# Rotated q and k made by permuting transfers, and the maxima turned with a 128-wide stationary operand

## Chip, cores and metric

One core of a Trainium2 chip runs the whole kernel in one launch. The metric is device time in microseconds (us), the median of three runs. The profile is of one more execution.

## What is computed

One token stream of 2048 tokens, 128 wide, is normalised (xn). An attention branch s and a gate g are made from xn, and the output is x + s * g. Cut to what matters here:

```python
q, k, v = split(xn @ w_qkv.T)            # 16 heads of 64
# rotate_half(x) = concatenate((-x[..., 1::2], x[..., ::2]), axis=-1)
q = q * cos + rotate_half(q) * sin + fenc
k = k * cos + rotate_half(k) * sin + fenc
attn = softmax(q @ k.T * 64 ** -0.5)
s = (attn @ v).reshape(n, 1024) @ w_out.T + b_out
g = silu(ffn(xn))                        # 64 experts, the best 8 of each token, and 2 shared ones
out = x + s * g
```

The rotation reads the odd elements of a head's 64 for its first half (negated) and the even ones for its second. fenc is one 64 x 2048 table that all heads share.

## The kernel before

The gate comes first (some 200 us): four chunks of 512 tokens, each through 20 blocks of hidden width. Then the attention runs over 16 heads. A head has four units of 512 queries, and a unit has eight steps of 256 keys, so a head is 32 steps, numbered 0 to 31 here (`sl` in the code). q, k, v and the probabilities are each held as a high and a low part of 16 bits, so that three products make one accurate product.

In a step PE makes the scores of the step three ahead (`scores`, four products of 512 columns, L547 and L548), the step's 24 products with v (L571 to L574, 64 or 65 columns each), and the step's auxiliary items (`items`, `aux`). Each auxiliary item fills one of three banks of `ps_a`, which DVE empties; PE waits for the bank's last reader. The items are:

- two products for the row maxima of a later unit (`max`, L383), which DVE reduces (L845);
- once a unit, in its step 2, the turn of that unit's 128 x 4 negated maxima into four rows (`turn_max`, L387): the maxima are the stationary operand and the unit matrix moves, both in 32 bits. DVE scales the rows into `max_r`, and two transfers put them into `qm2`;
- for the next head, four chunks of 512 tokens of q and k together (128 rows): `proj` (steps in `PROJ_AT`) and `rot` (`ROT_AT`). `rot` is the same projection with weight columns that the host has permuted. Each is three products of 512 columns (L365 to L367). DVE multiplies the first by cos (L860, to `turn1`) and the second by sin (L864, to `turn2`). POOL then adds fenc (L1066) and the two (L1068), ACT takes the high part (L648), and POOL the low part (L1042). `turn1` and `turn2` have two buffers each, so the cosine product of chunk c waits for the low part of chunk c - 2 (L859);
- four pieces of v, and once a unit the turn of the output (L401) and its product with w_out (L406, 128-wide stationary in 32 bits).

The softmax's exponentials are on ACT. The low parts of the probabilities are made by DVE (L952) in steps 0 to 15 and in the even ones after, one of a step's two, and otherwise by POOL (L1075). PE's score product for the key tile that DVE serves waits for DVE's low part of two steps before (L543). SP issues all transfers in program order, and waits in order too: in step 10 it starts the moves of the next head's q and k (`move`, three groups of six), each behind the low part of its chunk. The order of every engine is written out by hand in its own block; DVE splits the next head's weights into two parts in step 27 (`split_weights`, L834 and L836, 320 columns).

Of the kernel before, what the change touches and what calls it, by code (L numbers as in the profile page):

```python
# [16 lines left out]
P = 128  # L17
# [16 lines left out]
WCOLS = 5 * DH  # L34
# [13 lines left out]
MOVES_MAX = 12  # L48
# [3 lines left out]
PROJ_AT = (0, 3, 7, 9)  # L52
ROT_AT = (1, 5, 8, 11)
# [26 lines left out]
def items(U, s, last):  # L80
# [9 lines left out]
    if not (last and a == 1):  # L90
        for kind, steps in (("proj", PROJ_AT), ("rot", ROT_AT), ("v", V_AT)):
            if sl in steps:
                out.append((kind, steps.index(sl)))
# [8 lines left out]
THIRD = {"v": 2, "turn_max": 5, "proj": 3, "rot": 4, "turn_o": 3, "out_proj": 4}  # L102


def head_items():
    return [(k, c) for c in range(4) for k in ("proj", "rot")] + [("v", i) for i in range(len(V_AT))]
# [8 lines left out]
AP = sum(len(items(U, s, False)) for U in range(1, UNITS + 1) for s in range(STEPS))  # L115


def program(nc, x, w_head, wqkv_all, wf, bf, four, cos, sin, w_out, b_out, rw, rb, w1, b1, w2, b2, sb2,
            expand, eye, out):
    ctx = ExitStack()  # L120
    with ctx:
# [66 lines left out]
        turn2 = sb("turn2", [P, 2, 512], F32)  # L188
        qk_hi = sb("qk_hi", [P, N], F16)
# [14 lines left out]
        max_n = sb("max_n", [P, 2, QT], F32)  # L204
# [40 lines left out]
        v_high = sem("v_high")  # L245
        rope_a, rope_sum, hi_done, lo_done = sem("rope_a"), sem("rope_sum"), sem("hi_done"), sem("lo_done")
        moved_max, moved_rest = sem("moved_max"), sem("moved_rest")
# [10 lines left out]

        def aux_bank(k):

            return ps_a[:, (k + 1) % 3 if k >= 8 else k % 2, :]

        def aux_before(k):

            return k - 2 if k >= 10 else k - 1
# [5 lines left out]
        def _(sp):  # L271
# [19 lines left out]
            sp.wait_ge(gate_done, 4)  # L291

            def move(first, end, a, chunks):
# [3 lines left out]
                for dst, src, p0 in ((qm1[a][0:DH, c], qk_hi, 0), (qm1[a][DH:P, c], qk_lo, 0),  # L297
                                     (km1[a][0:DH, c], qk_hi, DH), (km1[a][DH:P, c], qk_hi, DH)):
                    sp.dma_start(dst, src[p0:p0 + DH, c]).then_inc(moved_max, DMA)
# [12 lines left out]
            def unit(U, g, k, last):  # L312
                qc, hd = U % NQ, U // NQ
                a = hd % 2
                if U == 1:
                    sp.wait_ge(aux_ready, k + AP * g)
                    sp.dma_start(wo_sb[:], w_out[g]).then_inc(wo_loaded, DMA)
                for s in range(STEPS):
                    for it in items(U, s, last):
                        k += 1  # L320
                        if it[0] == "turn_max":
                            max_row(it[1], k + AP * g)
                    if qc == 1 and s == MAX_AT and not (last and a == 1):
                        for first, end in ((0, 2), (2, 3), (3, 4)):
                            move(first, end, 1 - a, 4 * (hd + 1) + 8 * g)
# [5 lines left out]

            sp.wait_ge(lo_done, 4)
            for dst, src, p0 in ((qm1[0][0:DH, :], qk_hi, 0), (qm1[0][DH:P, :], qk_lo, 0),
                                 (km1[0][0:DH, :], qk_hi, DH), (km1[0][DH:P, :], qk_hi, DH)):
                sp.dma_start(dst, src[p0:p0 + DH, :]).then_inc(moved_max, DMA)
# [10 lines left out]
            for g in range(PAIRS - 1):  # L346
                kk = k
                for U in range(1, UNITS + 1):
                    kk = unit(U, g, kk, False)
# [11 lines left out]
        def _(pe):  # L361
# [7 lines left out]
            def aux(it, k, g, hn, wo_count, turned):  # L369
# [4 lines left out]
                if k >= 2:  # L374

                    pe.wait_ge(aux_free, aux_before(k) + AP * g)
                if kind == "max":
                    _, U, qt, kc = it
                    a, qc = (U // NQ) % 2, U % NQ
                    if qc == 0 and qt == 0 and kc == 0:  # L380
                        pe.wait_ge(moved_max, DMA * (4 + MOVES_MAX * (U // NQ)) + 2 * DMA * MOVES_MAX * g)
                    q0 = qc * QC + qt * P
                    last = mm(dst, qm1[a][:, q0:q0 + P], km1[a][:, kc * 512:(kc + 1) * 512], start=True, stop=True)  # L383
                elif kind == "turn_max":
                    U = it[1]
                    pe.wait_ge(max_ready, U + 1 + UNITS * g)
                    last = mm(dst[0:QT, 0:P], max_n[:, U % 2, :], eye_sb[:], start=True, stop=True)  # L387
                elif kind in ("proj", "rot"):
                    if it == ("proj", 0):
                        pe.wait_ge(w_split, hn + 1)  # L390
                    w = slice(0, P) if kind == "proj" else slice(P, 2 * P)
                    t = slice(it[1] * 512, (it[1] + 1) * 512)
                    last = mm3(dst, w_hi[:, w], w_lo[:, w], xh16[:, t], xl16[:, t])
                elif kind == "v":
                    for i in range(VT):
                        t = slice((VT * it[1] + i) * P, (VT * it[1] + i + 1) * P)
                        last = mm3(dst[:, i * DH:(i + 1) * DH], xh16[:, t], xl16[:, t], w_hi[:, 2 * P:], w_lo[:, 2 * P:])
# [4 lines left out]
                else:  # L402
                    pe.wait_ge(aux_free, turned + AP * g)
# [101 lines left out]
            def routed_chunk(t):  # L505

                for j in range(NBR):
# [9 lines left out]
                    if t == NQ - 2 and j % 2 == 1:  # L517
                        if j == 1:
                            pe.wait_ge(gate_done, 2)
                        aux(PRE[j // 2], j // 2, 0, 0, 0, 0)  # L520
# [77 lines left out]
            for k in range(8, len(PRE)):  # L598
# [9 lines left out]
            for g in range(PAIRS - 1):  # L608
                kk = k
                for U in range(1, UNITS + 1):  # L610
                    kk = unit(U, g, kk, False)
# [8 lines left out]
        def _(act):  # L620
# [20 lines left out]
            def high_part(c, hn, first):  # L641

                if c == 0 and not first:

                    act.wait_ge(moved_max, DMA * (4 + MOVES_MAX * (hn - 1)))
# [524 lines left out]
```

## Time and profile before

| | |
|---|---|
| median of three runs | 1466.27 us (1463.72 to 1468.29) |
| the profiled execution | 1465.97 us; its span 1464.1 us |
| busy | PE 96%, DVE 89%, ACT 79%, POOL 76% |
| PE's granted clock, mean | 0.981 |
| attention loop | from about 230 us on |

Busy times are unions of the records. PE and DVE overlap their instructions: a product's record of 0.38 us and a reduction's of 0.69 us are longer than what each adds to a dense stream, so costs are read from one start to the next. The page's two-digit shares and its 40 slices show the same pattern for all heads; one head says it all.

### The profile page before, as it was taken

To read this page: it belongs to the slowest core of one execution; us is meant where nothing else is said; L and a number is where in the kernel's file an instruction comes from. 1 tells how busy PE (TensorE), PEld (TensorE's weight loads), DVE (VectorE), ACT (ScalarE), POOL (GpSimd) and SP (SyncE) were. 2 spreads that over 40 slices of the span, in tenths; PEclk is the share of its full clock that TensorE was granted. 3 is DMA by queue.
4 is the path that set the end of the run, shared out by engine and by line. 5 is a ranking of instruction groups with operands and counts; after the bars stand their busy time and mean duration, and the time that the engine had idled before them with its cause. 6 is when DMAs were issued, how large, how long until landed. Compare 5 with 4: busy or idle time off the path is not lost.

```text
span 1464.1 us, 42177 instructions
## 1 busy us (share of the span) xinstructions
PE 1404.3 (96%) x17712; PEld 915.9 (63%) x17712; DVE 1307.6 (89%) x2323; ACT 1152.2 (79%) x1784; POOL 1107.1 (76%) x978
## 2 busy tenths in 40 slices
PE   7879978999999999999999999999999999999997
PEld 5658734666666666666666666666666666666665
DVE  6859888999999999999999999999999999999894
ACT  3724416988888888988898889888988888888985
POOL 2657644978787868797888778787978787868766
PEclk9989978999999999999999999999999999999998
DMA  6000020202020202010111102020202020201100
GB/s 245 5 0 1 1 48 2 50 2 50 2 52 2 50 2 46 8 42 9 27 26 24 28 4 49 2 49 2 52 2 49 2 51 2 49 2 43 35 2 30
DMA packets 33614, 42.19 MB, mean 29 GB/s; under 512 B 6865, under 2 KB 25969, under 8 KB 32625
## 3 DMA queue, kind: packets, MB, share of 16 engines
q1 hardware_dynamic: 33424, 39.50, 11.1%
q8 instruction: 139, 2.28, 0.7%
q14 instruction: 51, 0.41, 0.1%
HBM read 13.14 MB, written 1.05 MB: 10 GB/s over the span
## 4 chain that ended last, share of the span: by engine, by line
PE 84%; DVE 10%; issue 2%; SPq 1%; ACT 1%; DMA 1%; POOL 1%; DVEq 0%
PE ps_s L547 14%; PE ps_a L383 14%; PE ps_s L548 14%; PE ps_o L571 8%; PE ps_o L574 8%; PE ps_o L573 8%; DVE max_p L845 3%; PE ps_a L365 2%; PE ps_a L367 2%; PE ps_a L366 2%; PE ps_a L406 2%; DVE w_lo L836 1%; PE ps_a L387 1%; PE ps_h L365 1%; PE ps_h L367 1%
## 5 line engine op out<-in xcount | busy, mean ns | idle before, releaser
L1075 POOL TENSOR_TENSOR pl<-pf,ph 128x512 f16<-128x512 f32 x640 | 733.1, 1159 | 258.1 <-ACT pf L712 253.3
L845 DVE TENSOR_REDUCE max_p<-ps_a 128x1 f32<-128x512 f32 x1024 | 695.2, 687 | 70.8 <-PE ps_a L383 44.6
L704 ACT ACTIVATE ph<-ps_s 128x1024 f16<-128x1024 f32 x512 | 526.2, 1028 | 141.8 <-PE ps_s L548 137.1
L571 PE MATMUL ps_o<-v,ph 128*128 128x65 f16 x4096 | 455.4, 192 | 0.6 <-POOL pl L1075 0.5
L573 PE MATMUL ps_o<-v,ph 128*128 128x64 f16 x4096 | 455.4, 193 | 0.0
L574 PE MATMUL ps_o<-v,pl 128*128 128x65 f16 x4096 | 453.9, 192 | 0.0
L571 PEld LDWEIGHTS ps_o<-v,ph 128*128 128x128 f16 x4096 | 380.4, 97 | 89.8 <-issue 14.0
L573 PEld LDWEIGHTS ps_o<-v,ph 128*128 128x128 f16 x4096 | 376.8, 96 | 76.1 <-issue 0.2
L547 PE MATMUL ps_s<-qm,km 128*128 128x512 f16 x1024 | 388.3, 379 | 12.8 <-DVE pl L952 11.5
L383 PE MATMUL ps_a<-km,qm 128*128 128x512 f16 x1024 | 391.9, 385 | 4.9 <-DMA km<-qk_hi 4.9
L548 PE MATMUL ps_s<-qm,km 66*128 66x512 f16 x1024 | 390.4, 381 | 0.0
L574 PEld LDWEIGHTS ps_o<-v,pl 128*128 128x128 f16 x4096 | 378.0, 98 | 0.0
L712 ACT ACTIVATE pf<-ps_s 128x512 f32<-128x512 f32 x640 | 369.2, 602 | 0.0
L952 DVE TENSOR_TENSOR pl<-ps_s,ph 128x512 f16<-128x512 f32 x384 | 262.0, 682 | 6.9 <-ACT ps_s L715 3.4
L715 ACT ACTIVATE ps_s<-ps_s 128x512 f32<-128x512 f32 x384 | 235.2, 613 | 0.0
L383 PEld LDWEIGHTS ps_a<-km,qm 128*128 128x128 f16 x1024 | 100.8, 99 | 138.8 <-DVE max_p L845 13.9
L547 PEld LDWEIGHTS ps_s<-qm,km 128*128 128x128 f16 x1024 | 99.6, 97 | 81.9 <-DVE pl L952 20.2
L1029 POOL TENSOR_TENSOR hid_lo<-hid,hid_hi 128x512 fp32r<-128x512 f32 x80 | 107.4, 1352 | 50.3 <-DVE hid_hi L896 33.9
L548 PEld LDWEIGHTS ps_s<-qm,km 66*128 66x128 f16 x1024 | 98.8, 96 | 59.6 <-issue 0.8
L655 ACT ACTIVATE hid<-ps_h,b_sb 128x512 f32<-128x512 f32 x80 | 55.1, 688 | 83.0 <-PE ps_h L367 80.7
L1068 POOL TENSOR_TENSOR turn<-turn 128x512 f32<-128x512 f32 x60 | 76.1, 1268 | 4.7
L1066 POOL TENSOR_TENSOR turn<-turn,fenc 128x512 f32<-128x512 f32 x60 | 76.3, 1272 | 0.0
(148 smaller groups left out, 1562.3 us busy)
## 6 DMA issues: line engine op xcount, KB each, us to landing
qm<-qk_hi SPq DMA_DIRECT2D x30, 128.0 KB, 2.4
km<-qk_hi SPq DMA_DIRECT2D x30, 128.0 KB, 2.4
qm<-qk_hi SPq DMA_DIRECT2D x60, 64.0 KB, 2.1
km<-qk_hi SPq DMA_DIRECT2D x60, 64.0 KB, 2.1
w_sb<-w SPq DMA_DIRECT2D x2, 1280.0 KB, 7.2
w_in<-w_head SPq DMA_DIRECT2D x16, 160.0 KB, 2.5
qm<-max_r SPq DMA_DIRECT2D x128, 1.0 KB
qm<-qk_lo SPq DMA_DIRECT2D x15, 128.0 KB, 2.4
```

The source lines that it names most:

```text
L383: last = mm(dst, qm1[a][:, q0:q0 + P], km1[a][:, kc * 512:(kc + 1) * 512], start=True, stop=True)
L547: mm(dst, km1[a][:, kt], qm1[a][:, q], start=True, stop=False)
L548: last = mm(dst, km2[a][0:DH + 2, kt], qm2[a][0:DH + 2, q], start=False, stop=True)
L571: mm(dst[:, 0:OW], ph[:, L % 4, c], v_sb[a][:, kt, 0:OW], start=(kt == 0 and qt == 0), stop=False, skip_group_check=True)
L573: mm(dst[:, 0:DH], ph[:, L % 4, c], v_sb[a][:, kt, VW - DH:VW], start=False, stop=False, skip_group_check=True)
L574: last = mm(dst[:, 0:OW], pl[:, L % 4, c], v_sb[a][:, kt, 0:OW], start=False, stop=(kt == NT - 1), skip_group_check=True)
L704: nc.scalar.activation(ph[:, L % 4, :].rearrange("p (i q) -> p i q", i=2), ps_s[:, L % 2, :, :], ACT.Exp, scale=SCALE)\
L712: nc.scalar.activation(pf[:, n % PF, :], ps_s[:, L % 2, i, :], ACT.Exp, scale=SCALE).then_inc(exp_pool, 1)
L715: nc.scalar.activation(ps_s[:, L % 2, 0, :], ps_s[:, L % 2, 0, :], ACT.Exp, scale=SCALE).then_inc(exp_dve, 1)
L845: V.tensor_reduce(max_p[:, U % 2, qt, kc:kc + 1], src, AX.X, ALU.max).then_inc(aux_free, 1)
L952: V.tensor_tensor(pl[:, L % 4, 0:QC], ps_s[:, L % 2, 0, :], ph[:, L % 4, 0:QC], ALU.subtract).then_inc(pl_dve, 1)
L1075: G.tensor_tensor(pl[:, L % 4, c], pf[:, n % PF, :], ph[:, L % 4, c], ALU.subtract).then_inc(pl_pool, 1)
```

## The change

1. The `rot` items are gone. DVE takes both products, cos and sin, from the one bank of `proj`. The sin table is permuted on the host so that the product with sin is made ahead of the permutation. SP then issues four transfers a chunk (`swap`), each of 32 partitions: every second partition of `turn2` to a run of 32 partitions of a new tile `swapped`. POOL adds fenc and `turn1` to `swapped` when all four have landed.
2. The steps move: `PROJ_AT` from (0, 3, 7, 9) to (0, 2, 6, 8). POOL's sums stood one step behind `ROT_AT` (steps 2, 6, 9, 12) and stand now in `ADD_AT` (3, 5, 9, 11). The low parts go from steps 4, 8, 11, 14 to 5, 7, 11, 13, with ACT's high part one step ahead of each.
3. The head's weights shrink from 320 columns to 192, in their load and in DVE's split.
4. `max_n` is 128 columns wide, zero but for the first four, and the turn of the maxima writes 128 rows, of which four are read.
5. The moves' semaphore is split by group, and the first two chunks of maxima wait for the first group, the others for their own. Ahead of the loop, the four chunks come at blocks 1, 5, 9 and 13 of a chunk of the gate, with the sums at 4, 8 and 12 and after the last.

```diff
-WCOLS = 5 * DH
+WCOLS = 3 * DH
-PROJ_AT = (0, 3, 7, 9)
-ROT_AT = (1, 5, 8, 11)
+PROJ_AT = (0, 2, 6, 8)
+ADD_AT = (3, 5, 9, 11)
...
+        swapped = sb("swapped", [P, 2, 512], F32)
...
-        max_n = sb("max_n", [P, 2, QT], F32)
+        max_n = sb("max_n", [P, 2, P], F32)
...
+            def swap(c, consumed):
+
+                sp.wait_ge(aux_free, consumed)
+                for h in range(2):
+                    for odd in range(2):
+                        to, of = h * DH + (1 - odd) * DH // 2, h * DH + odd
+                        sp.dma_start(swapped[to:to + DH // 2, c % 2, :], turn2[of:h * DH + DH:2, c % 2, :]).then_inc(swap_done[c % 2], DMA)
...
+                        elif it[0] == "proj":
+                            swap(it[1], k)
...
-                    last = mm(dst[0:QT, 0:P], max_n[:, U % 2, :], eye_sb[:], start=True, stop=True)
-                elif kind in ("proj", "rot"):
+                    last = mm(dst[:, 0:P], max_n[:, U % 2, :], eye_sb[:], start=True, stop=True)
+                elif kind == "proj":
...
-                    if sl - 2 in ROT_AT and not (last and U // NQ == 1):
-                        high_part(ROT_AT.index(sl - 2), U // NQ + 1 + 2 * g, False)
+                    if sl - 1 in ADD_AT and not (last and U // NQ == 1):
+                        high_part(ADD_AT.index(sl - 1), U // NQ + 1 + 2 * g, False)
...
                     V.scalar_tensor_tensor(out=turn1[:, c % 2, :], in0=src, scalar=rope_scale[:, 0:1],
-                                           in1=cos_sb[:, c * 512:(c + 1) * 512], op0=ALU.mult, op1=ALU.mult).then_inc(aux_free, 1)
-                elif kind == "rot":
-                    c = it[1]
+                                           in1=cos_sb[:, c * 512:(c + 1) * 512], op0=ALU.mult, op1=ALU.mult)
                     V.scalar_tensor_tensor(out=turn2[:, c % 2, :], in0=src, scalar=rope_scale[:, 0:1],
                                            in1=sin_sb[:, c * 512:(c + 1) * 512], op0=ALU.mult, op1=ALU.mult).then_inc(aux_free, 1)
...
-            def rope_add(c, hn, k):
-
-                pool.wait_ge(aux_free, k)
-                G.tensor_tensor(turn2[:, c % 2, :], turn2[:, c % 2, :], fenc[:, c * 512:(c + 1) * 512], ALU.add).then_inc(rope_a, 1)
+            def rope_add(c, hn):
+
+                pool.wait_ge(swap_done[c % 2], 4 * DMA * (2 * hn + c // 2 + 1))
+                G.tensor_tensor(swapped[:, c % 2, :], swapped[:, c % 2, :], fenc[:, c * 512:(c + 1) * 512], ALU.add).then_inc(rope_a, 1)
...
-                    if prep and sl - 1 in ROT_AT:
-                        rope_add(ROT_AT.index(sl - 1), hn, rot_k)
-                    if prep and sl - 3 in ROT_AT:
-                        low_part(ROT_AT.index(sl - 3), hn)
+                    if prep and sl in ADD_AT:
+                        rope_add(ADD_AT.index(sl), hn)
+                    if prep and sl - 2 in ADD_AT:
+                        low_part(ADD_AT.index(sl - 2), hn)
```

On DVE, from step 2 of the first head on (`max_p` is a maximum, `pl` a low part of the probabilities, `max_r` the turned maxima, `turn` the two products), before:

```order
L947 TENSOR_REDUCE max_n<-max_p 128x4
L845 TENSOR_REDUCE max_p<-ps_a 128x1
L952 TENSOR_TENSOR pl<-ps_s,ph 128x512
L845 TENSOR_REDUCE max_p<-ps_a 128x1
L852 TENSOR_SCALAR max_r<-ps_a 4x128
L854 SCALAR_TENSOR_TENSOR max_r<-ps_a,max_r 4x128
L845 TENSOR_REDUCE max_p<-ps_a 128x1
L952 TENSOR_TENSOR pl<-ps_s,ph 128x512
L845 TENSOR_REDUCE max_p<-ps_a 128x1
L860 SCALAR_TENSOR_TENSOR turn<-ps_a,rope_scale,cos_sb 128x512
```

and now:

```order
L967 TENSOR_REDUCE max_n<-max_p 128x4
L866 TENSOR_REDUCE max_p<-ps_a 128x1
L972 TENSOR_TENSOR pl<-ps_s,ph 128x512
L866 TENSOR_REDUCE max_p<-ps_a 128x1
L873 TENSOR_SCALAR max_r<-ps_a 4x128
L875 SCALAR_TENSOR_TENSOR max_r<-ps_a,max_r 4x128
L881 SCALAR_TENSOR_TENSOR turn<-ps_a,rope_scale,cos_sb 128x512
L883 SCALAR_TENSOR_TENSOR turn<-ps_a,rope_scale,sin_sb 128x512
L866 TENSOR_REDUCE max_p<-ps_a 128x1
L972 TENSOR_TENSOR pl<-ps_s,ph 128x512
```

The cosine product that stood in step 3 comes in step 2, and the sine product of the same chunk, which stood in step 5, comes right behind it, both behind the turned maxima.

On POOL, from the first sum of a head to the low part of its chunk 1, before:

```order
L1066 TENSOR_TENSOR turn<-turn,fenc 128x512
L1068 TENSOR_TENSOR turn<-turn 128x512
L1075 TENSOR_TENSOR pl<-pf,ph 128x512 x2
L1042 TENSOR_TENSOR qk_lo<-turn,qk_hi 128x512
L1075 TENSOR_TENSOR pl<-pf,ph 128x512 x2
L1066 TENSOR_TENSOR turn<-turn,fenc 128x512
L1068 TENSOR_TENSOR turn<-turn 128x512
L1075 TENSOR_TENSOR pl<-pf,ph 128x512 x2
L1042 TENSOR_TENSOR qk_lo<-turn,qk_hi 128x512
```

and now:

```order
L1086 TENSOR_TENSOR swapped<-swapped,fenc 128x512
L1088 TENSOR_TENSOR turn<-turn,swapped 128x512
L1095 TENSOR_TENSOR pl<-pf,ph 128x512 x2
L1086 TENSOR_TENSOR swapped<-swapped,fenc 128x512
L1088 TENSOR_TENSOR turn<-turn,swapped 128x512
L1062 TENSOR_TENSOR qk_lo<-turn,qk_hi 128x512
L1095 TENSOR_TENSOR pl<-pf,ph 128x512 x2
L1062 TENSOR_TENSOR qk_lo<-turn,qk_hi 128x512
```

The low part of chunk 0 stood ahead of chunk 1's two sums, two low parts of probabilities before them, and stands now right behind them.

## Rows read from the trace of the kernel before

**Rows 1.** The page's part 4: the chain that ended last, by engine.
```profile
PE 84%; DVE 10%; issue 2%; SPq 1%; ACT 1%; DMA 1%; POOL 1%; DVEq 0%
```

**Rows 2.** Windows (head 7's halves, head 8's second): length, busy us per engine, clock, DMA.
```profile
770.56:810.84 40.28, 40.28 (x539) 25.34 (x536) 38.44 (x68) 34.72 (x55) 34.72 (x31) 1.00 0.15 33
...
810.84:848.71 37.87, 37.66 (x551) 24.96 (x548) 34.63 (x62) 32.10 (x50) 27.50 (x26) 1.00 0.06 15
...
888.99:924.69 35.70, 34.68 (x526) 22.13 (x523) 32.02 (x58) 32.27 (x51) 28.77 (x27) 1.00 0.09 19
```

**Rows 3.** Timeline, PE, a chunk's product of three: start us, us, line, op.
```profile
800.01 0.38 PE L365 MATMUL ps_a<-xh,w_hi 128*128 128x512 f16 x1
...
800.66 0.19 PE L571 MATMUL ps_o<-v,ph 128*128 128x65 f16 x1
```

**Rows 4.** Timeline, PE, the turn of one unit's maxima.
```profile
797.63 0.19 PE L574 MATMUL ps_o<-v,pl 128*128 128x65 f16 x1
...
797.75 0.38 PE L387 MATMUL ps_a<-eye_sb,max_n 128*4 128x128 f32 x2
...
798.06 0.20 PE L571 MATMUL ps_o<-v,ph 128*128 128x65 f16 x1
```

**Rows 5.** Timeline, PE, four products with a 128-wide f32 stationary.
```profile
807.22 1.14 PE L406 MATMUL ps_a<-wo_sb,ot_sb 128*128 128x128 f32 x8
...
808.19 0.19 PE L571 MATMUL ps_o<-v,ph 128*128 128x65 f16 x1
```

**Rows 6.** Groups of instructions, PEld: xcount | busy us, mean ns | idle before.
```profile
L406 PEld LDWEIGHTS ps_a<-wo_sb,ot_sb 128*128 128x128 f32 x256 | 31.9, 196 | 1.6 <-DVE ot_sb L873 1.4
...
L387 PEld LDWEIGHTS ps_a<-eye_sb,max_n 128*4 128x4 f32 x128 | 5.8, 84 | 6.0 <-DVE max_p L845 2.0 <-issue 0.8
```

**Rows 7.** Timeline, DVE, from a rotation product on.
```profile
775.89 0.74 DVE L864 SCALAR_TENSOR_TENSOR turn<-ps_a,rope_scale,sin_sb 128x512 f32<-128x512 f32 x1
...
776.55 0.17 DVE L957 RECIPROCAL o_rec<-o_raw 128x4 f32<-128x4 f32 x1
...
777.37 0.68 DVE L952 TENSOR_TENSOR pl<-ps_s,ph 128x512 f16<-128x512 f32 x1
...
777.97 0.68 DVE L845 TENSOR_REDUCE max_p<-ps_a 128x1 f32<-128x512 f32 x1
...
778.57 0.27 DVE L852 TENSOR_SCALAR max_r<-ps_a 4x128 f16<-4x128 f32 x1
...
779.21 0.69 DVE L845 TENSOR_REDUCE max_p<-ps_a 128x1 f32<-128x512 f32 x1
```

**Rows 8.** Timeline, DVE then PE: a low part made, and the score product after.
```profile
799.71 0.68 DVE L952 TENSOR_TENSOR pl<-ps_s,ph 128x512 f16<-128x512 f32 x1
...
801.59 0.38 PE L547 MATMUL ps_s<-qm,km 128*128 128x512 f16 x1
```

**Rows 9.** Waits: engine line waited for: us in total, times, longest us.
```profile
PE ps_s L547 <- DVE pl L952: 11.5, 19, 1.7
```

**Rows 10.** Groups of instructions: the weights' split on DVE, a rotation sum on POOL.
```profile
L836 DVE SCALAR_TENSOR_TENSOR w_lo<-w_in,wmax,w_hi 128x320 f16<-128x320 f32 x16 | 21.1, 1316 | 0.6
...
L1066 POOL TENSOR_TENSOR turn<-turn,fenc 128x512 f32<-128x512 f32 x60 | 76.3, 1272 | 0.0
```

**Rows 11.** Timeline, POOL then DVE: chunk 0's low part, chunk 2's cosine product.
```profile
782.60 1.15 POOL L1042 TENSOR_TENSOR qk_lo<-turn,qk_hi 128x512 f16<-128x512 f32 x1
...
790.43 0.74 DVE L860 SCALAR_TENSOR_TENSOR turn<-ps_a,rope_scale,cos_sb 128x512 f32<-128x512 f32 x1
```

**Rows 12.** DMA issues: KB each, median us to landing; two issues on SP's timeline.
```profile
qm<-qk_hi SPq DMA_DIRECT2D x60, 64.0 KB, 2.1
...
qm<-qk_hi SPq DMA_DIRECT2D x2, 256.0 KB, 4.4
...
801.51 1.24 SPq L299 DMA_DIRECT2D km<-qk_hi  x2
```

**Rows 13.** Window of the last routed chunks, before the attention loop.
```profile
160.00:200.00 40.00, 35.95 (x156) 25.00 (x154) 36.45 (x51) 13.71 (x21) 27.49 (x21) 0.99 0.00 1
```

More of the change, by code:

```diff
@@ L90, in items @@
     if not (last and a == 1):
-        for kind, steps in (("proj", PROJ_AT), ("rot", ROT_AT), ("v", V_AT)):
+        for kind, steps in (("proj", PROJ_AT), ("v", V_AT)):
             if sl in steps:
@@ L98, in items @@
     return out
-THIRD = {"v": 2, "turn_max": 5, "proj": 3, "rot": 4, "turn_o": 3, "out_proj": 4}
+THIRD = {"v": 2, "turn_max": 5, "proj": 3, "turn_o": 3, "out_proj": 4}
 def head_items():
-    return [(k, c) for c in range(4) for k in ("proj", "rot")] + [("v", i) for i in range(len(V_AT))]
+    return [("proj", c) for c in range(4)] + [("v", i) for i in range(len(V_AT))]
 def max_items(U):
@@ L289, in _, with move @@
             sp.dma_start(w_in[:], w_head[0]).then_inc(w_loaded, DMA)
-            sp.wait_ge(gate_done, 4)
-            def move(first, end, a, chunks):
+            def move(part, first, end, a, chunks):
                 sp.wait_ge(lo_done, chunks + end)
@@ L321, in unit @@
                         if it[0] == "turn_max":
-                            max_row(it[1], k + AP * g)
+                            max_row(it[1], k)
+                        elif it[0] == "proj":
+                            swap(it[1], k)
                     if qc == 1 and s == MAX_AT and not (last and a == 1):
-                        for first, end in ((0, 2), (2, 3), (3, 4)):
-                            move(first, end, 1 - a, 4 * (hd + 1) + 8 * g)
+                        for part, (first, end) in enumerate(((0, 2), (2, 3), (3, 4))):
+                            move(part, first, end, 1 - a, 4 * (hd + 1) + 8 * g)
                 if qc == 1 and not last:
@@ L329, in unit @@
                 return k
+            for c in range(4):
+                swap(c, c + 1)
+            sp.wait_ge(gate_done, 4)
             sp.wait_ge(lo_done, 4)
@@ L596, in unit @@
                 return k
-            for k in range(8, len(PRE)):
+            for k in range(4, len(PRE)):
                 aux(PRE[k], k, 0, 0, 0, 0)
@@ L939, in _ @@
             routed_chunk(NQ - 2)
+            rope_add(3)
             keep_gate(NQ - 1)
@@ L993, in finish @@
                 V.tensor_tensor(o_sb[:, t, :], s_acc[:, t, :], x_again[:, t, :], ALU.add).then_inc(fin, 1)
-            for k in range(8, len(PRE)):
+            for k in range(4, len(PRE)):
                 aux(PRE[k], k, 0, 0, True, 0)
                 if PRE[k] == ("v", NV - 1):
-                    link(V.memset(s_acc[:], 0.0))
+                    V.memset(s_acc[:], 0.0)
+                    link(V.memset(max_n[:], 0.0))
                 if PRE[k] == ("max", 0, QT - 1, KC - 1):
@@ L1128, in constants @@
     sin[:DH // 2] *= -1
+    turned = np.empty_like(sin)
+    turned[SWAP] = sin
     ff = (pos * np.arange(1, 17, dtype=np.float32)).astype(np.float64)
```

90 lines of the change are left out of this document (46 added, 44 removed).

## The prediction

> **What bounds the kernel now.** First the chain of waits by engine [rows 1]: 84% of it is PE, 10% DVE. The reader should see that one engine sets the time and that DVE is the only other with a share. The chain does not say how far DVE is behind, so the second view is windows of one head, cut at step 0, step 16 and the next step 0 [rows 2]. The same two windows in head 8 read alike, so one head stands for fifteen. In the first half (40.28 us, with all the projection work) PE has no idle time and DVE 1.84 us by its records. In the second (37.87 us in an odd head, 35.70 here in an even one) PE idles 0.21 and 1.02 us, and DVE 3 us or more. So work taken off PE in the first half is worth its full time only as far as DVE can follow. Records overlap, so DVE's real load is read from starts.
>
> **PE's side.** A `rot` item is three products of 512 columns; such an item takes 800.01 to 800.66, so 0.65 us [rows 3]. A head loses four: 2.60 us, all in its first half, on the path.
>
> The turn of the maxima takes 797.63 to 798.06, 0.43 us, of which 0.03 is the product ahead: 0.40 [rows 4]. Its two passes (a 32-bit product appears as x2) are spaced wider than full-width passes: the product with w_out, also 32 bits and 128 moving columns but 128 stationary ones, does eight passes in 807.22 to 808.19, 0.12 each [rows 5]. Two of these are 0.24, so the turn gives back 0.16, four times a head: 0.64. Bounds: at best the turn hides altogether and gives 0.40, at worst its loads cost what their records say. Those are 196 ns against 84 [rows 6], 0.11 more a pass, so 0.22 lost a turn. I take 0.16, since the eight passes are the nearest thing to what will run, in the same stream of products.
>
> The Trainium skill speaks against this edit. "TensorE: Matmul & The Clock Gate", section "LDWEIGHTS (loading the stationary operand)", has a load cost its columns over 1.2 GHz, so 128 columns take longer than four, and the section on weight-path modes keeps the fast load for 128 columns of types other than 32 bits. By that an estimate from the page is about 0.10 us more a pass. The load records go the page's way, the spacing of the passes does not.
>
> The split of the weights holds DVE in step 27, and PE then waits for a low part: 11.5 us in 19 waits over the run [rows 9]. The second product of the split takes 1.32 us for 320 columns [rows 10]; at 192 it is 0.79 if it goes by columns, and the first shrinks too, 0.8 us together as an estimate. The waits are short, so most go: 0.5 us a head (11.5 over 15 heads is 0.77, of which I leave a third). Bounds 0 and 0.77.
>
> Together PE could save 2.60 + 0.64 + 0.5 = 3.74 us a head.
>
> **DVE's side.** Neither product of the rotation goes away; they only come back to back. From starts [rows 7]: a low part 0.60, a reduction 0.60, a rotation product 0.66, the two operations on the turned maxima 0.64, and 0.82 for a reduction with the two small ones ahead (so 0.21 for these). A plain step is two reductions and a low part, 1.80. PE's plain step is about 2.03: 40.28 less 5.2 for eight chunk items, 0.8 for two turns and some 1.8 for one turned output, its product and a piece of v (an estimate from rows 5's passes), over 16.
>
> Now steps 0 to 2. PE has 3 x 2.03 + 2 x 0.65 + 0.24 = 7.63 us. DVE has 3 x 1.80 + 4 x 0.69 + 0.64 + 0.21 = 9.0 (0.69: 0.66 and a little ahead of a reduction). DVE ends 1.4 us late. The wait behind it is PE's for the low part of two steps before, which has some 1.2 us to spare: made from 799.71, followed by its reduction 0.60 later, needed at 801.59 [rows 8]. Plain steps 3 to 5 repay 3 x 0.23. Steps 6 to 8 are 7.39 for PE and 8.16 for DVE, 0.8 more debt, and one new wait adds to it.
>
> That wait is the cosine product of chunk 2, which may overwrite `turn1` only after the low part of chunk 0. Before, that was made from 782.60 to 783.75 and the product began at 790.43, 6.7 us later [rows 11]. Now the low part stands behind chunk 1's sums on POOL, and these behind the transfers. Issued at 0.62 us each (1.24 for two) [rows 12], the fourth starts 1.86 after DVE's sine product and lands 2.1 later (64 KB rows) at +4.0. Two sums of 1.27 [rows 10] and a low part of 1.15 [rows 11] end at +7.7. DVE gets there after steps 3 to 5 and three operations of step 6, +7.2. So it waits 0.5. Behind it on DVE stand the sine product, the next steps' reductions, for which PE's banks wait, and step 7's low part.
>
> The debt peaks at 1.4 - 0.7 + 0.8 + 0.5 = 2.0 us against 1.2 to spare, plus 0.3 of a second turn in step 10 and what the first peak costs: 1.2 us a head given back to DVE. The lower bound is nothing: DVE's whole first half is 28.8 (48 reductions and low parts) + 5.5 + 1.7 + about 2 for output and v = 38.0, against PE's 37.4, and over 1 us of it can slide into the second half. The upper is the full debt at each peak, 1.4 + 2.0 = 3.4.
>
> **POOL, ACT, SP.** POOL has the same operations, and 5.6 us idle in the first half [rows 2], so 1.4 a chunk for transfers that land late. ACT's high parts keep their distance to the sums. SP gets 240 more issues in the loop, 2.5 us a chunk, between waits that end steps later. In step 2 they stand behind the maxima's rows; `swap` of chunk 3 is ahead of step 10's moves, so it is not caught behind their waits. The moves start a step earlier at the end; I count nothing for it. The load of the weights is 96 KB for 160, hidden.
>
> **Ahead of the loop.** In 160 to 200 us PE is busy 35.95 and DVE 36.45 of 40 [rows 13]: four items off PE are 2.6 us, but DVE keeps all its products and now waits for transfers. I take 1.5 (0 to 3). Zeroing `max_n` lies beside the first moves.
>
> **The sum.** Fifteen heads prepare a next one: 15 x (3.74 - 1.2) = 38.1. The last has only its turns, 0.6. The start 1.5. That is 40.2 off the profiled execution's 1465.97: 1425.8. The median of the runs is 0.3 above that execution, so I say 1426. With DVE's 3.4 a head instead of 1.2 it would be 1459, with nothing given back 1408; the other bounds (the split 0 to 0.77 a head, the turn 0.40 each, the start 0 to 3) are within that.
>
> **Rivals.**
> - *PE stays the bound.* DVE's debt slides through and costs nothing. For it: 38.0 against 37.4 is nearly even. Against: DVE's bursts in steps 0 to 2 and 6 to 8 are larger than the low part's margin. 15 x 3.74 + 0.6 + 1.5 = 58.2: 1408. Chance 0.13.
> - *The wide stationary costs more.* Each turn loses 0.22 instead of giving 0.16 [rows 6], 0.38 x 62 = 24 us if all are on the path. One half of them stands where DVE sets the pace and hides about half of that: 18 us, 1444. For it: the load records; against: the spacing of rows 5. Chance 0.10. The page named above would give this one.
> - *The transfers land late, and it becomes slower.* Place: POOL's sum of each chunk, three steps after its projection. All four read every second partition, which no row here shows. If each took what 256 KB take, 4.4 [rows 12], the sums would be 2.3 late; 1.4 is POOL's idle share, so 0.9 x 60 = 54 us are lost: 1480. It is slower from 0.67 us of loss a chunk on, so from a landing time of about 4.2 us. Against: 64 KB take 2.1, and these are fewer and longer rows. Chance 0.07.
> - *DVE and POOL eat it all.* The low part's wait comes at chunks 2 and 3 and is 1.3 longer each, 2.6 a head with the 1.2: 1426 + 39 = 1465, no change. For it: DVE holds 38 of 40 us already. Against: chunk 3's low part has no sums ahead of it. Chance 0.06.
>
> **The numbers.** My forecast has 0.64. A difference under 0.3% (4.4 us) could not be told from none here. Faster: 0.64 + 0.13 + 0.10 and 0.01 of the late transfers = 0.88. Same 0.06, slower 0.06. The range for 8 in 10 leaves out most of the two last rivals: 1409 to 1444.
>
> **What would show it.** No `rot` products: PE has 192 fewer instructions of 512 columns. A head's first half at 38.2 us or near, with PE idle about 1 us and ended by DVE's low part (L972), most of it in steps 3 to 4 and 7 to 10; the second halves 0.8 shorter. The turn at 0.27 us from the product ahead to the next. The transfers landing within 2.1 us of issue, the cosine product of chunk 2 waiting about 0.5 for POOL. Wrong if PE's waits name POOL or ACT more than DVE, if the turn is as long as before or longer, or if POOL waits for the transfers in every chunk.

## The result: faster by 1.3%, half of the forecast gain

The kernel before took 1466.1 us in four runs (1463.7 to 1468.3), the changed one 1447.1 in four (1443.3 to 1449.3). The ratio is 0.987, its 95% interval 0.984 to 0.990. So it is faster, and by more than a measurement can confuse with no change, but the 19 us saved (20.3 between the two profiled executions) are half of the 40 forecast, and 1447 lies above the range of 1409 to 1444.

**The chain.** Part 4 of the page of the changed kernel, then its part 1. They answer to [rows 1], where PE had 84% of the chain and DVE 10%.

```profile
PE 63%; DVE 22%; POOL 5%; issue 4%; ACT 3%; DMA 2%; SPq 1%; DVEq 0%
```

```profile
PE 1366.8 (95%) x17520; PEld 901.5 (62%) x17520; DVE 1292.4 (90%) x2324; ACT 1147.9 (80%) x1784; POOL 1106.9 (77%) x978
```

DVE's share of the chain has doubled, and POOL's went from 1% to 5%. The busy shares alone would not say so: PE still leads by them.

**The windows.** They are cut as in [rows 2], at step 0, at step 16 and at the next step 0: an even head (6) and then an odd one (7) of the changed kernel. The columns are the stretch, its length, then busy time of PE, PE's loads, DVE, ACT and POOL, the granted clock, the DMA share and GB/s.

```profile
689.37:727.97 38.60, 38.13 (x526) 24.06 (x523) 37.48 (x68) 34.34 (x55) 32.70 (x30) 1.00 0.25 57
727.97:762.90 34.93, 34.31 (x527) 22.51 (x523) 31.80 (x58) 32.17 (x51) 29.42 (x27) 1.00 0.10 22
762.90:802.34 39.44, 38.18 (x526) 24.13 (x523) 37.58 (x68) 34.42 (x55) 33.86 (x31) 1.00 0.27 59
802.34:839.84 37.50, 37.35 (x550) 25.26 (x547) 34.36 (x62) 32.10 (x50) 28.36 (x26) 1.00 0.07 15
```

Before, PE was busy for the whole 40.28 us of the first half. Now it idles 0.5 to 1.3 us there. In the mean of the 15 heads the first halves are 1.05 us shorter (1.72 forecast) and the second halves 0.39 (0.82 forecast). From the starts of step 0 the whole difference of the two spans, 1464.1 and 1443.8, comes apart so:

| stretch | before | after | difference | forecast |
|---|---|---|---|---|
| up to step 0 of head 0 | 233.55 | 236.41 | +2.9 | -1.5 |
| 15 heads | 1151.34 | 1129.75 | -21.6 | -38.1 |
| last head and the end | 79.21 | 77.64 | -1.6 | -0.6 |

**The waits.** From the changed kernel's list: what waited for what, us in total, times, longest.

```profile
PE ps_s L566 <- DVE pl L972: 23.2, 43, 1.7
...
DVE turn L881 <- POOL qk_lo L1062: 12.7, 15, 1.7
...
POOL swapped L1086 <- DMA swapped<-turn: 6.0, 11, 1.1
```

PE's wait for DVE's low part was 11.5 us in 19 [rows 9] and has doubled. The second row is the forecast wait of chunk 2's cosine product for POOL: once a head, 0.85 us (0.5 forecast). The third is small: POOL waits for a transfer in 11 of 60 chunks. The page's row of these transfers has them landing as fast as other 64 KB [rows 12]:

```profile
swapped<-turn SPq DMA_DIRECT2D x256, 64.0 KB, 2.1
```

**The turn.** PE's timeline (start, duration, line, operation) around one turn of maxima, answering to [rows 4].

```profile
769.53 0.19 PE L593 MATMUL ps_o<-v,pl 128*128 128x65 f16 x1
769.56 0.47 PE L406 MATMUL ps_a<-eye_sb,max_n 128*128 128x128 f32 x2
769.86 0.19 PE L590 MATMUL ps_o<-v,ph 128*128 128x65 f16 x1
```

From the product ahead to the next one are 0.33 us, where they were 0.43. Steps with a turn and nothing else new, such as step 26, are 0.117 us shorter than before (2.336 for 2.453; 0.16 forecast). The record has grown to 0.47 and is misleading: the spacing is what the stream pays.

**The cosine product.** POOL's timeline, then DVE's, in the same head. [rows 11] had 6.7 us between POOL's low part and DVE's cosine product.

```profile
777.31 1.27 POOL L1086 TENSOR_TENSOR swapped<-swapped,fenc 128x512 f32<-128x512 f32 x1
778.65 1.27 POOL L1088 TENSOR_TENSOR turn<-turn,swapped 128x512 f32<-128x512 f32 x1
779.88 1.16 POOL L1062 TENSOR_TENSOR qk_lo<-turn,qk_hi 128x512 f16<-128x512 f32 x1
```

```profile
779.67 0.68 DVE L866 TENSOR_REDUCE max_p<-ps_a 128x1 f32<-128x512 f32 x1
781.14 0.75 DVE L881 SCALAR_TENSOR_TENSOR turn<-ps_a,rope_scale,cos_sb 128x512 f32<-128x512 f32 x1 [0.80 <-POOL qk_lo L1062]
```

This is the place that the prediction described: two sums and then the low part on POOL, and DVE behind them, here for 0.80 us.

### The profile page after: what moved, and what is told of

It is laid out like the page before. It is cut to its first block, busy times and chain, and to the rows that moved or that the text cites. A ratio compares the mean times of both kernels' runs of the same rounds, so it can differ in the third digit from the quotient of the medians.

```text
span 1443.8 us, 42094 instructions
## 1 busy us (share of the span) xinstructions
PE 1366.8 (95%) x17520; PEld 901.5 (62%) x17520; DVE 1292.4 (90%) x2324; ACT 1147.9 (80%) x1784; POOL 1106.9 (77%) x978
## 3 DMA queue, kind: packets, MB, share of 16 engines
HBM read 12.09 MB, written 1.05 MB: 9 GB/s over the span
## 4 chain that ended last, share of the span: by engine, by line
PE 63%; DVE 22%; POOL 5%; issue 4%; ACT 3%; DMA 2%; SPq 1%; DVEq 0%
PE ps_s L566 11%; PE ps_s L567 11%; PE ps_a L402 10%; DVE max_p L866 8%; PE ps_o L592 6%; PE ps_o L593 6%; PE ps_o L590 6%; DVE pl L972 3%; DVE turn L881 2%; DVE turn L883 2%; PE ps_a L425 2%; POOL pl L1095 2%; ACT ph L725 2%; DMA swapped<-turn 1%; DVE w_lo L857 1%
## 5 line engine op out<-in xcount | busy, mean ns | idle before, releaser
L866 DVE TENSOR_REDUCE max_p<-ps_a 128x1 f32<-128x512 f32 x1024 | 685.8, 682 | 52.8 <-PE ps_a L402 42.2
L592 PE MATMUL ps_o<-v,ph 128*128 128x64 f16 x4096 | 448.6, 193 | 0.0
L590 PE MATMUL ps_o<-v,ph 128*128 128x65 f16 x4096 | 448.0, 192 | 0.6 <-POOL pl L1095 0.5
L593 PE MATMUL ps_o<-v,pl 128*128 128x65 f16 x4096 | 446.8, 192 | 0.0
L1086 POOL TENSOR_TENSOR swapped<-swapped,fenc 128x512 f32<-128x512 f32 x60 | 76.2, 1270 | 6.1 <-DMA swapped<-turn 6.0
L1088 POOL TENSOR_TENSOR turn<-turn,swapped 128x512 f32<-128x512 f32 x60 | 76.1, 1268 | 4.7
```

Of the source, the lines that this page charges most:

```text
L590: mm(dst[:, 0:OW], ph[:, L % 4, c], v_sb[a][:, kt, 0:OW], start=(kt == 0 and qt == 0), stop=False, skip_group_check=True)
L592: mm(dst[:, 0:DH], ph[:, L % 4, c], v_sb[a][:, kt, VW - DH:VW], start=False, stop=False, skip_group_check=True)
L593: last = mm(dst[:, 0:OW], pl[:, L % 4, c], v_sb[a][:, kt, 0:OW], start=False, stop=(kt == NT - 1), skip_group_check=True)
L866: V.tensor_reduce(max_p[:, U % 2, qt, kc:kc + 1], src, AX.X, ALU.max).then_inc(aux_free, 1)
```

## The experiments

All were timed against the kernel before, in the same group and on the same chip (medians 1466.7, 1465.9 and 1467.0 in the three groups). Edits are against the changed kernel, the first against the one before. Savings of the later runs are told against the changed kernel's 1447.1, which was timed apart from them.

**The turn alone.**

```diff
-        max_n = sb("max_n", [P, 2, QT], F32)
+        max_n = sb("max_n", [P, 2, P], F32)
...
-                    last = mm(dst[0:QT, 0:P], max_n[:, U % 2, :], eye_sb[:], start=True, stop=True)
+                    last = mm(dst[:, 0:P], max_n[:, U % 2, :], eye_sb[:], start=True, stop=True)
```

> The kernel before with only the 128-wide stationary operand in the turn of the maxima (and its zeroing). The forecast's term was 0.16 us a turn, 62 turns: 10 us off, 1456. The changed kernel's second halves of heads, which have two turns and no projection, are 0.37 us shorter, 0.13 of it in the step of the split: 0.12 a turn, so 7 us off, 1459. If the wide loads cost what their records say, it is 14 us slower, 1480. Start of the first head: as before (233.6 us) if the late start of the changed kernel (236.4) is not from this part.

1459.7 us, ratio 0.9953 (0.994 to 0.997): 7.0 us less. Its windows in head 7:

```profile
770.07:810.11 40.04, 40.04 (x539) 25.62 (x536) 38.34 (x68) 34.70 (x55) 34.64 (x31) 1.00 0.15 33
810.11:847.77 37.66, 37.45 (x550) 25.25 (x547) 34.55 (x62) 32.10 (x50) 27.64 (x26) 1.00 0.06 15
```

Both halves are 0.2 shorter than [rows 2], two turns of 0.117 each. The loop begins at 234.9 us, 1.3 later than before, but the stretch ahead is what ran longer: counted from the end of one and the same low part of the gate, POOL's 62nd, it is 74.1 us to the loop, against 74.2 before.

**All but the turn** (`max_n` and the turn as before).

```diff
-        max_n = sb("max_n", [P, 2, P], F32)
+        max_n = sb("max_n", [P, 2, QT], F32)
```

> The changed kernel with the turn of the maxima narrow again (4 columns). Theory A (DVE's summed work sets the first half of a head, PE the second): only the 31 turns of second halves show, 31 x 0.12 = 4 us more, 1451; first halves stay at 39.4 us in odd heads. Theory B (PE still sets both): all 62 turns show, 7 us more, 1454, and first halves grow by 0.24.

1452.5 us, ratio 0.9904 (0.989 to 0.992): 5.4 more than the changed kernel, between what theories A and B gave. Second halves lose the full 0.24, first halves 0.12 in most heads (0.18 in the mean): there DVE hides up to half of what PE's turn costs. Counted as above, the loop starts after 76.2 us, against the changed kernel's 77.3, so this run does not acquit the turn of the late start. The rival of the costly wide stationary has fallen.

**POOL's low part ahead of the next sums**, which takes away the cosine product's wait.

```diff
+                    if prep and sl - 2 in ADD_AT:
+                        low_part(ADD_AT.index(sl - 2), hn)
                     if prep and sl in ADD_AT:
                         rope_add(ADD_AT.index(sl), hn)
-                    if prep and sl - 2 in ADD_AT:
-                        low_part(ADD_AT.index(sl - 2), hn)
```

> The changed kernel with one order turned on POOL: in steps 5 and 11 the low part of the earlier chunk ahead of the two sums of the later one. It takes away DVE's wait for chunk 0's low part (12.7 us in 15 waits), and delays the sums by 1.1 us. Theory A (DVE is full, and its waits come on top of its work): 15 x 0.85 = 13 us less, 1434, first halves near 38.6. Theory C (the whole loss in the first half, 1.9 us, comes from that wait and its queue): 28 us less, 1419. Theory D (what costs is the burst of two rotation products in one step against the small margin of PE's score product): little changes in steps 3 and 4, so at most 5 us less, 1442.

1441.6 us, ratio 0.983 (0.982 to 0.985), 5.5 less. The wait is gone from the list. Odd heads' first halves fell to 38.6, but even ones rose from 38.6 to 39.0, in steps 14 and 15: the sums are later now and ACT waits for them (14.7 us in 16 waits). The gain was smaller than the theory of the sum (A, 1434) gave, and at the edge of what the theory of bursts (D, 1442) allowed.

**The chunks spread out.**

```diff
-PROJ_AT = (0, 2, 6, 8)
-ADD_AT = (3, 5, 9, 11)
+PROJ_AT = (0, 3, 7, 10)
+ADD_AT = (3, 6, 10, 13)
```

> The changed kernel with the four chunks further apart: projections in steps 0, 3, 7 and 10, sums in 3, 6, 10 and 13. No DVE instruction less; the wait for chunk 0's low part goes, since that is in step 5 and the product in 7. Theory A (sum of DVE's work): only the wait comes back, 13 us less, 1434. Theory D (bursts against the margin): all of the 1.9 us a head, 28 us less, 1419. The moves to the next head end a step and a half later; if they are late for step 18, PE waits there on a transfer and it is slower by that.

1438.1 us, ratio 0.981 (0.979 to 0.983), 9 less, short of A's 1434 and far from D's 1419.

**The same in even thirds**, with bursts at other places.

```diff
-PROJ_AT = (0, 2, 6, 8)
-ADD_AT = (3, 5, 9, 11)
+PROJ_AT = (0, 3, 6, 9)
+ADD_AT = (3, 6, 9, 12)
```

> The changed kernel with projections in steps 0, 3, 6 and 9 and sums in 3, 6, 9 and 12: as in the spread run (38.5 and 38.6 us a first half, 1438) but no projection in a step that also turns the maxima. Theory A (sum of DVE's work, 38.0 by starts): first halves stay at 38.5, 1438. Theory D (bursts: in the spread run steps 10 and 12 alone were 0.6 long): that 0.6 goes, first halves 37.9 to 38.0, 8 us less, 1430.

1438.2 us, ratio 0.981 (0.979 to 0.983), which is A's number and not D's (1430). A first half of head 7 in each, spread and then thirds:

```profile
760.47:799.06 38.59, 37.98 (x527) 24.10 (x524) 37.50 (x68) 34.61 (x55) 33.21 (x30) 1.00 0.25 55
```

```profile
760.73:799.31 38.58, 38.14 (x526) 24.10 (x523) 37.43 (x68) 34.52 (x55) 33.56 (x30) 1.00 0.26 57
```

Different places, the same 38.6, in nearly every head. These are all the rows of DVE's timeline in that second window before which it waited at all (the bracket at the end of each):

```profile
783.69 0.69 DVE L972 TENSOR_TENSOR pl<-ps_s,ph 128x512 f16<-128x512 f32 x1 [0.44 <-ACT ps_s L736]
...
796.86 0.69 DVE L895 TENSOR_TENSOR s_acc<-ps_a,s_acc 128x512 f32<-128x512 f32 x1 [0.19 <-PE ps_a L425]
797.79 1.34 DVE L866 TENSOR_REDUCE max_p<-ps_a 128x1 f32<-128x512 f32 x2 [0.23 <-PE ps_a L402]
```

The waits are in step 9 and in steps 14 and 15. Between them, up to 783.25 and from 783.69 to 796.67, DVE goes from one operation to the next without one. PE loses 1.1 us against its own lengths of the steps, 0.4 of it in steps 2 to 5 and 0.7 in steps 10 to 12, and nothing in the others (means of heads 1 to 14; its own length is that of before, less the `rot` item and the turn's 0.117). The spread run loses the same 1.1, the second part of it nearly all in step 12. So what holds a spread half is DVE's work in these two stretches: where the bursts lie in them matters little.

It is not the sum of DVE's work over the whole half. These rows of the same timeline give the spacings where nothing waits:

```profile
763.53 0.74 DVE L881 SCALAR_TENSOR_TENSOR turn<-ps_a,rope_scale,cos_sb 128x512 f32<-128x512 f32 x1
764.19 0.74 DVE L883 SCALAR_TENSOR_TENSOR turn<-ps_a,rope_scale,sin_sb 128x512 f32<-128x512 f32 x1
764.84 0.68 DVE L866 TENSOR_REDUCE max_p<-ps_a 128x1 f32<-128x512 f32 x1
...
768.64 0.27 DVE L873 TENSOR_SCALAR max_r<-ps_a 4x128 f16<-4x128 f32 x1
768.94 0.28 DVE L875 SCALAR_TENSOR_TENSOR max_r<-ps_a,max_r 4x128 f16<-4x128 f32 x1
769.15 0.67 DVE L866 TENSOR_REDUCE max_p<-ps_a 128x1 f32<-128x512 f32 x1
```

A rotation product is 0.66, the two operations on the turned maxima 0.51. With 0.60 for each of the 48 reductions and low parts, 0.2 twice for the small ones and 2.0 for output and v, DVE's half is an estimated 37.4 us, no more than PE's 37.45 and less than the 38.0 of the prediction. By this timeline the 1.1 us are lost because DVE's spare time comes where it is of no use: in step 9 it waits for ACT, and in steps 14 and 15 for PE.

**No sine product.** The transfers read the cosine product, so the rotated part is not the reference's; DVE has 2.6 us less to do in a first half, and the transfers can start a product earlier.

```diff
-                    V.scalar_tensor_tensor(out=turn2[:, c % 2, :], in0=src, scalar=rope_scale[:, 0:1],
-                                           in1=sin_sb[:, c * 512:(c + 1) * 512], op0=ALU.mult, op1=ALU.mult).then_inc(aux_free, 1)
```

> The changed kernel without DVE's product with sin; the four permuting transfers read the cosine product instead, so the rotated part is not what the reference has. DVE has 4 x 0.66 us less a head, nothing else goes. Theory A: DVE falls to 35.4 us in the first half and PE's 37.4 bound it: 2 us a head less, 1417, but the wait for POOL's low part now starts earlier and keeps part: up to 1430. Theory C: the first half stays within 0.5 us of 39.2, since POOL's chain is as before.

1425.1 us, ratio 0.972 (0.971 to 0.974), 22 less.

```profile
754.37:792.24 37.87, 37.63 (x527) 24.38 (x524) 35.53 (x64) 34.42 (x55) 33.86 (x31) 1.00 0.28 61
```

This is an odd head; the even ones have 37.45. That is PE's own length: 40.28 less four items of 0.65 and two turns of 0.117 is 37.45. The odd heads' 0.4 more is in step 8, where DVE still waits 0.8 us for POOL's low part.

**Two low parts from DVE to POOL, two back in the second half.**

```diff
-    return step < 16 or step % 2 == 0
+    return (step < 16 and step not in (4, 10)) or (step >= 16 and step % 2 == 0) or step in (21, 27)
```

> The changed kernel with two low parts of probabilities of each head's first half moved from DVE to POOL (those made in steps 2 and 8), and two of the second half from POOL to DVE. Theory A (the sum of DVE's work and wait sets the first half): 2 x 0.60 less on DVE, 1.2 us a head or 18 us less, 1429, if POOL can take them; POOL's sums come later by up to 1.16 us, so the wait for chunk 0's low part may stay or grow. Theory C (POOL's chain sets it): no gain or slower, 1447 to 1455.

1439.9 us, ratio 0.983 (0.982 to 0.984). Step 4 lost its stall (2.38 us for 2.86, means of heads 1 to 14), but step 8 grew from 3.34 to 3.64, where DVE waits for POOL's low part (15.7 us in 14). Far from the 1429 that the sum alone would give.

**The same with even thirds.**

> The same with two low parts of each first half moved from DVE to POOL and two of the second half the other way. Theory A: DVE 1.2 us less in the first half, so PE's 37.4 sets it: 17 us less than the run without it if that is at 38.5, 1421. Theory D: no more than what the bursts still cost, 1428 or so. If POOL has too little left (40 low parts and the sums), it is slower than without.

1437.0 us, ratio 0.980 (0.979 to 0.982), against 1438.2 for the thirds alone: within the spread, and far from the 1421 that A gave. With 1.2 us less for DVE most odd first halves fell to 38.2 and the even ones stayed at 38.5: once more the sum over the half is not what holds it. A wait from its list, which the thirds alone do not have, points at what does:

```profile
ACT qk_hi L669 <- POOL turn L1088: 19.3, 30, 1.3
```

DVE had room, and it seems that POOL's chain took its place. Even second halves also grew by 0.2 us.

**The split of the weights cut in two**, its products in steps 26 and 30 in place of both in 27.

```diff
-SPLIT_AT = 27
+SPLIT_AT = 26
+LOW_AT = 30
...
-                        split_weights(hn + 1)
+                        split_high(hn + 1)
+                    if sl == LOW_AT and not last:
+                        split_low(hn + 1)
```

> The changed kernel with the two products of the weights' split apart, the high part in step 26 and the low part in step 30 (both were in 27). In the changed kernel step 29 is still 0.65 us longer than a plain one, since DVE is held 2.06 us on end in step 27. Theory E (it is the length of that hold against the margin of PE's score product): second halves 0.6 us shorter, 9 us less, 1438. On the durations: at 192 columns they were 0.82 and 1.14, against 0.79 and 1.32 at 320, so columns do not set them. Theory F (DVE waits for the end of POOL's running instruction when both read and write on-chip memory only): each will vary from a floor under 0.5 up to about 1.3, by where POOL is; theory G (they cost per column, and 192 columns have some fixed overhead): both keep 0.82 and 1.14 in any place.

1436.2 us, ratio 0.9805 (0.978 to 0.983), 10.8 less; 9.1 of it are the second halves of 15 heads, 0.60 shorter each. The second half of an odd head and the even one before were 37.50 and 34.93; here the odd one reads

```profile
796.18:833.19 37.01, 37.01 (x550) 25.41 (x547) 33.55 (x62) 32.10 (x50) 28.32 (x26) 1.00 0.07 17
```

with no idle time of PE at all, and even ones take 34.12. And the same operation on the same 192 columns costs another amount; first its row in the changed kernel, then here (shortest/median/longest ns, from when to when in the run):

```profile
L857 DVE SCALAR_TENSOR_TENSOR w_lo<-w_in,wmax,w_hi x16: 419/1233/1246, 107.6 to 1284.4; 128x192 f16<-128x192 f32 x16
```

```profile
L861 DVE SCALAR_TENSOR_TENSOR w_lo<-w_in,wmax,w_hi x16: 408/418/707, 106.1 to 1280.7; 128x192 f16<-128x192 f32 x16
```

In half of the heads it takes 0.41 here, with no POOL instruction running when it starts, and in the others 0.71. The high part, by its row here, has grown from a median of 0.85 to 1.03:

```profile
L856 DVE TENSOR_SCALAR w_hi<-w_in,wmax x16: 320/1027/1029, 105.8 to 1271.5; 128x192 f16<-128x192 f32 x16
```

What they cost is seen beside POOL. The changed kernel's DVE, and POOL, at one split:

```profile
829.87 0.85 DVE L855 TENSOR_SCALAR w_hi<-w_in,wmax 128x192 f16<-128x192 f32 x1
830.76 1.25 DVE L857 SCALAR_TENSOR_TENSOR w_lo<-w_in,wmax,w_hi 128x192 f16<-128x192 f32 x1
```

```profile
828.34 3.45 POOL L1095 TENSOR_TENSOR pl<-pf,ph 128x512 f16<-128x512 f32 x3
```

POOL's three run back to back, 1.15 each, so one ends near 830.6 and the last at 831.8. DVE's two end at 830.7 and 832.0, each just behind one of these ends. No idle time stands before either, so it is their records that hold the time blocked. It is so all through the run: `w_hi` ends 0.11 to 0.12 us behind the end of a POOL instruction in 15 of the 16 splits, `w_lo` 0.21 to 0.22 in 14, and the one split with POOL idle (at 107 us) takes 0.32 and 0.42. The Trainium skill has it in "SBUF — State Buffer", section "SBUF: two separate sides": VectorE and GpSimd share a port pair, taken whole for an instruction, and the one that comes second is blocked until the first is done. It names for VectorE the operations with two SBUF inputs, or in a fast mode. This trace agrees, with 1.23 us blocked against 0.42 free. So theory F holds, and G, that columns set the durations, has fallen. `w_lo` is of the first kind; `w_hi` has one such input, and no row shows its mode.

The two edits in one, moving the products apart and away from POOL's instructions, were not timed singly: what the shorter low part is worth, and what the break in DVE's hold of 2.1 us, is open.

**The start.** Fewer conditions on the work ahead of the loop: the last SiLU gate before the last chunk's high part, the banks of the first three pieces of v (items 4 to 6) released by an earlier event, the zeroings ahead of the pieces of v.

```diff
-                return k - 1 if k < 4 else k
+                return k - 1 if k < 4 else 4
...
+            silu_gate(NQ - 1)
             high_part(3, 0, True)
-            silu_gate(NQ - 1)
...
+            V.memset(s_acc[:], 0.0)
+            link(V.memset(max_n[:], 0.0))
```

> The changed kernel with three edits ahead of the loop: ACT takes the gate's last function ahead of the fourth chunk's high part; the first three pieces of v wait for the four chunks only and not for each other; the two zeroings stand ahead of the pieces of v. The loop's first score row stood at 236.4 us against 233.6 before (0.9 of it at the end of the gate, 0.5 to 2 in the pieces of v and the zeroing, about 1.5 in the landing of the first moves). If these orders cause it, 236.4 falls to 234.0 to 235.5 and the time by 1 to 2.5 us; if it is only the landing of the moves, to no less than 235.5.

1444.3 us, ratio 0.985 (0.983 to 0.987), 2.8 less, with an interval that overlaps the changed kernel's. The loop begins at 237.4, later than the 234.0 to 235.5 hoped for and than the changed kernel's 236.4; but this execution was 2.5 us behind before these edits can act (granted clock 0.95 in 110 to 160 us, where it was 1.00). From the gate's 62nd low part to the loop it took 75.8 us, against 77.3 and, before the change, 74.2. By that count half of the late start was given back, and half was not found.

**All three together**: even thirds, split apart, the start's edits.

> All together: projections in steps 0, 3, 6 and 9, the split apart, and the start's three edits. The sum: 1438 for the thirds, 9 less if theory E holds, 1 to 2.5 less for the start: 1427 to 1428. If DVE's load in the first half and the split share one cause, less than the sum: 1430 or more.

1426.9 us (1426.4 to 1428.0, four runs), ratio 0.973 (0.972 to 0.975): faster than both kernels. Head 7:

```profile
753.68:792.28 38.60, 38.16 (x526) 24.11 (x523) 37.54 (x68) 34.55 (x55) 33.50 (x31) 1.00 0.27 59
792.28:829.29 37.01, 37.01 (x550) 25.42 (x547) 33.55 (x62) 32.10 (x50) 28.65 (x27) 1.00 0.07 16
```

That is the sum that was forecast, 1427 to 1428, and 20.2 less than the changed kernel, where the single savings (8.9, 10.8 and 2.8) add up to 22.5. The first half is that of the thirds, the second that of the split apart, where PE never idles; the first still stands 1.1 above PE's own length.

## Why the prediction was too low

**What held.** The `rot` products are gone, PE's first half is 2.83 us lighter, DVE becomes the bound, the wait on PE that grew names DVE's low part, and the losses fall in steps 4 and 7 to 10, as said. Transfers of every second partition land in 2.1 us; the rival in which they are late has fallen, and so have the two in which PE stays the bound and in which DVE and POOL eat all.

**Where the 20 us went.** Four terms, from the table above and the runs:

- *What DVE gives back*: 1.2 us a head forecast, 1.8 measured (2.83 off PE less 1.05 gained). 15 x 0.58 = 8.7 us. This is the step that failed most. The working let the first peak's debt of 1.4 pass against a low part with some 1.2 us to spare, so that it cost 0.2. In the changed kernel this peak costs 0.7 (0.10 in step 2, 0.60 in step 4, means of heads 1 to 14). The debt itself was not larger: with the spacings above DVE's three steps are 8.7 us against PE's 7.7, so 1.0. It is the margin that was wrong. [rows 8] were taken in step 12. At step 0, where this burst starts, the trace of the kernel before has

```profile
769.99 0.68 DVE L952 TENSOR_TENSOR pl<-ps_s,ph 128x512 f16<-128x512 f32 x1
...
771.21 0.38 PE L547 MATMUL ps_s<-qm,km 128*128 128x512 f16 x1
```

  for the low part and the score product that waits for it, in head 7: 0.62 us to spare behind the 0.60 of the low part, and so in every head. Where PE does wait it starts 0.13 behind, so 0.5 could be used up, and 1.0 less 0.5 comes near the 0.7 (an estimate). The later peak and the second turn were forecast at 0.8 + 0.3 and cost 1.04 (0.18, 0.66 and 0.20 in steps 7, 8 and 10), with DVE's wait for POOL at 0.85 for 0.5; that the total is close there is in part luck, since odd heads lose 1.3 and even ones 0.75. The prediction's parts also add up to 1.3 and not 1.2.

  The lower bound, nothing, let DVE's excess slide into the second half. It does not slide: with the chunks spread, in two ways, the first half stays 1.1 above PE's 37.45, and the second halves are as in the changed kernel (36.07 to 36.10 us in the mean). Only when a product is left out does the half drop to 37.45, in even heads. The other 0.7 of the 1.8 is what the closer bursts and the wait for POOL add, since spreading takes that off.
- *The split*: 0.5 forecast, 0.16 measured (0.39 in the second halves less two turns). 15 x 0.34 = 5.2 us. The step was "at 192 it is 0.79 if it goes by columns". It goes by POOL: the two products' means went from 785 and 1316 ns for 320 columns to these for 192 (groups of the kernel before, then of the changed one; us busy, mean ns):

```profile
L834 DVE TENSOR_SCALAR w_hi<-w_in,wmax 128x320 f16<-128x320 f32 x16 | 12.6, 785 | 0.0
```

```profile
L857 DVE SCALAR_TENSOR_TENSOR w_lo<-w_in,wmax,w_hi 128x192 f16<-128x192 f32 x16 | 18.2, 1136 | 0.6
L855 DVE TENSOR_SCALAR w_hi<-w_in,wmax 128x192 f16<-128x192 f32 x16 | 13.1, 821 | 0.0
```

  The first even grew. Step 29, the second behind the split, takes 2.63 us in the changed kernel where a plain one takes 2.03; with the products apart it takes 2.03.
- *The turn*: 0.16 forecast, 0.117 measured: 60 x 0.043 = 2.6 us. Mechanism right, and the spacing of [rows 5] was the right row; the load records of [rows 6] were not. By the rule of the Trainium skill that the prediction weighed ("TensorE: Matmul & The Clock Gate", section "LDWEIGHTS (loading the stationary operand)") the wide load would cost more; the runs do not bear that out, by 0.117 us a turn the other way. The turn alone gained 7.0 us, and 5.4 in the changed kernel, where DVE hides part of it.
- *The start*: 1.5 saved forecast, 2.9 lost: 4.4 us. The step said that DVE waits for transfers there and still counted only a gain. In the trace it waits 1.25 us for them ahead of the fourth chunk's sum:

```profile
198.36 1.54 DVE L902 TENSOR_TENSOR swapped<-swapped,fenc 128x512 f32<-128x512 f32 x1 [1.25 <-DMA swapped<-turn]
```

  Behind that, the first products for the maxima, in the loop's preparation, start at 213.63 and not at 211.27, and only 0.9 of these 2.4 us are there when the work ahead of v's pieces ends. The other 1.5 is in when the moved parts land (8.9 us behind that end, 7.4 before), although the last move that they wait for is issued at 206.6, for 207.1 before; it lands 6.9 us later, for 4.0. Why is open; with the start's edits 0.6 of the 1.5 were left, and the part ahead was as late as in the changed kernel. Whether the turn has a share in the late start is not settled either: alone it added nothing (74.1 us for 74.2), but with it narrow again the changed kernel's count fell from 77.3 to 76.2.

The four make 8.7 + 5.2 + 2.6 + 4.4 = 20.9 us, less 1.0 that the last head gained more than forecast: 19.9, which is 40.2 forecast less 20.3 measured.

**What was argued only.** That DVE's work in two stretches holds a spread half is read from one head's timeline and the steps' lengths; no run took work from one stretch alone. Leaving out the sine product took away work, bursts and 0.66 us of the transfers' delay at once. The 0.7 of bursts and POOL's wait together was not taken apart further: the run with the low part ahead took the wait away and brought a delay in steps 14 and 15 with it.

## What to carry to other kernels

When work is taken off the bounding engine, go through both engines' work step by step, by start-to-start times, from one place where the next engine is held back to the following one. Over such a stretch its sum sets the pace, even where the two sums over the whole half are level, as here at 37.4 us each. Read the margin where the burst will fall: it was 0.6 us there, and 1.3 in the row that the working used. Price a VectorE operation that reads and writes SBUF alone by what GpSimd is doing at that moment, not by its columns, and place it where GpSimd is idle. Judge small products by the spacing of the stream, not by the length of their records.

## What the chip did that was not expected

- The 192-column two-input operation takes 0.42 us alone and 1.23 beside GpSimd's 1.15 us instructions. Behind the end of GpSimd's instruction it ends 0.21 us later, and its one-input partner 0.11 (0.35 and 0.18 with 320 columns, in the kernel before). Moving it by three steps and its partner by one was worth 10.8 us over the run, as much as all the spreading of chunks, 9 us.
- A 32-bit turn with 4 stationary columns costs the stream 0.117 us more than one with 128, though its load has fewer columns.
- Transfers from every second partition, 32 rows of 2 KB, land in 2.1 us, like any other 64 KB here.
